# Four-layer graph network: the Tanh layer's destination half summed per node, the attribute split moved into the first layer

**Profiler page.** One profiled execution on the slowest core, in us unless ns is written; L12 is line 12 of the kernel. 1 busy time (PEld: TensorE's weight loads), 2 busy tenths in 40 slices (PEclk: granted clock), 3 DMA queues, 4 the chain that ended last, 5 costly groups with the idle time before them and its releaser, 6 DMA issues. The chain is left out here.

```text
span 17052.5 us, 401574 instructions
## 1 busy us (share of the span) xinstructions
PE 11947.5 (70%) x107269; PEld 8925.0 (52%) x107892; DVE 13417.7 (79%) x28508; ACT 7108.0 (42%) x21970; POOL 10211.0 (60%) x11420
## 2 busy tenths in 40 slices
PE   1555555555508888888888888886738888888888
PEld 0444444444405555555555555554426666666666
DVE  4666666666639999999999999991039999999998
ACT  0454555555414444444444444440013333333333
POOL 3676677777616666666666666650017667676675
PEclk8666666666658888888888888888969999999999
DMA  2555555555531111111111111117931111111111
GB/s 82 98 101 101 101 101 102 101 102 101 97 108 30 30 30 30 30 30 30 30 30 30 30 29 30 30 26 303 407 126 24 23 24 23 23 24 23 23 23 23
DMA packets 2485622, 1153.45 MB, mean 68 GB/s; under 512 B 2058514, under 2 KB 2419839, under 8 KB 2481390
## 3 DMA queue, kind: packets, MB, share of 16 engines
q1 hardware_dynamic: 2148986, 930.33, 22.6%
q0 software_dynamic: 336528, 221.78, 8.6%
HBM read 767.02 MB, written 383.38 MB: 67 GB/s over the span
## 5 line engine op out<-in xcount | busy, mean ns | idle before, releaser
L1261 POOL DMA_INDIRECT w_rows<-table,w_idx x9375 | 8925.3, 952 | 3587.8 <-issue 2745.2
L1557 PE MATMUL w_p_w<-w_w,w_ht 128*128 128x256 f32 x12500 | 2925.4, 390 | 544.0 <-DVE w_prodv L1499 544.0
L1557 PEld LDWEIGHTS w_p_w<-w_w,w_ht 128*128 128x128 f32 x12500 | 2365.4, 193 | 1059.6 <-DVE w_prodv L1499 730.9
L1243 PE MATMUL w_p_deg<-w_hot_lo,w_hot_row 128*128 128x196 bf16 x6250 | 1798.9, 336 | 1483.3 <-DVE w_hot_lo L1201 1476.2
L1765 DVE TENSOR_TENSOR w_prod<-w_p_xe,w_he 128x512 f32<-128x512 f32 x3125 | 2114.3, 677 | 153.2 <-PE w_p_xe L1892 135.2
L1086 ACT ACTIVATE w_dist<-row_iota,w_negrel 128x32 f32<-128x32 f32 x9375 | 2179.7, 315 | 20.6 <-DMA w_pair<-pair_cols 20.6
L1226 ACT CAST w_counts<-w_p_count 128x784 bf16<-128x784 f32 x1875 | 1246.0, 707 | 2072.6 <-PE w_p_count L1244 2010.9
L1770 DVE TENSOR_TENSOR w_prodv<-w_p_wv,w_v 128x384 f32<-128x384 f32 x3125 | 2056.4, 658 | 0.0
L1528 ACT ACTIVATE w_ht<-w_p_h 128x640 f32<-128x640 f32 x1250 | 811.6, 701 | 2588.2 <-PE w_p_h L1549 2588.2
L1244 PE MATMUL w_p_count<-w_hot_lo,w_hot_row 128*128 128x196 bf16 x6250 | 1809.1, 336 | 0.0
L1243 PEld LDWEIGHTS w_p_deg<-w_hot_lo,w_hot_row 128*128 128x128 bf16 x6250 | 831.1, 133 | 1611.0 <-issue 1487.7
(11 more groups left out here) (201 smaller groups left out, 18370.3 us busy)
## 6 DMA issues: line engine op xcount, KB each, us to landing
counts<-w_counts SPq DMA_DIRECT2D x1250, 245.0 KB
d_rows<-counts SPq DMA_DIRECT2D x388, 784.0 KB
w_rows<-table,w_idx POOLq DMA_INDIRECT x9375
w_rel_row<-rel_row SPq DMA_DIRECT2D x625, 120.0 KB
w_edge<-e SPq DMA_DIRECT2D x625, 80.0 KB
w_idx<-src SPq DMA_DIRECT2D x1875, 2.5 KB
w_negrel<-negrel SPq DMA_DIRECT2D x1875, 2.5 KB
w_nodes<-split SPq DMA_DIRECT2D x1875, 2.0 KB
```

The lines of the kernel that those rows point to most:

```text
L1243: nc.tensor.matmul(p_deg[:], hot_row[s2][:, b, :], hot_lo[s2][:, b, :], start=False, stop=False, skip_group_check=True)
L1261: pool.indirect_dma_start(out=rows[:, t, :], out_offset=None, in_=table[0:N, :], in_offset=bass.IndirectOffsetOnAxis(ap=idx[:, t:t + 1], a ...
L1557: last = nc.tensor.matmul(p_w[:, t * 256:(t + 1) * 256], ht[g.slot(2)][:, k, t * P:(t + 1) * P], w2[:, k, :], start=k == 0, stop=k == 1)
```

**Starting point.**

| what | value |
|---|---|
| time, median of 3 | 17061.05 us (17051.3 to 17064.8) |
| the profiled execution | 17054.12 us, span 17052.5 us |
| granted TensorE clock, mean | 0.832 |
| busy over the span | DVE 79%, PE 70%, POOL 60%, PEld 52%, ACT 42% |
| L1261 gathers, per piece | 952 ns, 9375 of them |
| DMA packets | 2485622, of them 2058514 under 512 B |

**Computes.**

```python
xs = concat([x[src, :8], x[dst, :8]])                      # 16 scalars: 8 of the source, 8 of the destination
xv = concat([x[src, 8:].reshape(E, 8, 3), x[dst, 8:].reshape(E, 8, 3)])   # 16 vectors
h = 2 ** 0.5 * relu(emb @ W1 / 10 ** 0.5)                  # emb: 10 attributes per edge
w = (h @ W2 / 4).reshape(E, 7, 16, 8)
s_out, g_out = ...                                         # from xs and the dots of xv with the unit vector
v_out = ... + einsum('eui,euw->ewi', xv, w_vec)            # the sum over u: 8 of the source, 8 of the destination
gates = 1.593 * tanh(g_out)
edge_ftr = concat([1.593 * tanh(s_out), gates[:, :, None] * v_out]) * norm[:, None]
return segment_sum(edge_ftr, dst)
```

**Modification.**

- Layer 1: of the product with the vector weights only the source half stays per edge, as three products over all five tiles. The destination half of the weights is copied by ScalarE, multiplied by the gate and summed by node as 64 further message columns; after the layer, `window_sums` multiplies these sums with the node's own vectors. A ninth column of each sum holds the former `vout`, so that the addition `vsum` falls away.
- Layer 1: the one-hot table of the window gather is built by two ScalarE activations instead of one VectorE comparison; the three dot products are added by one VectorE reduction instead of two GpSimd additions.
- Layer 0: loads, splits and stores the attributes of layers 1 and 3, group by group; `split_embedding` is gone. Row buffers go from two to four.
- Layer 3: the ninth column likewise.
- Index loads have semaphores of their own in layers 0, 1 and 3. Transfers of 125 partitions are split into 112 and 13.

```diff
+def start_halves(eng, out, in_, sem):
+    for a, b in ((0, 112), (112, NP)):
+        eng.dma_start(out[a:b], in_[a:b]).then_inc(sem, 16)
...
 def window_sums(nc, a, layer):
...
+            for c in range(PARTS):
+                dve.wait_ge(turned, c + 1)
+                for bank in range(4):
+                    j0, j1 = 7 * bank, min(7 * bank + 7, PJ)
+                    for k in range(3):
+                        last = vec.tensor_mul(mix[c % 2][:, j0:j1, k, :].rearrange("p j (w u) -> p j w u", u=8),
+                                              p_part[:, c % 2, bank, 0:(j1 - j0) * 64].rearrange("p (j w u) -> p j w u", w=8, u=8),
+                                              spread(ends[:, c * PJ + j0:c * PJ + j1, :, k], [NP, j1 - j0, 8, 8], 2))
+                last.then_inc(taken, 1)
+                dve.wait_ge(taken, c + 1)
+                vec.tensor_reduce(mixed_sum[c % 2][:], mix[c % 2][:].rearrange("p j k (w u) -> p j k w u", u=8), AX.X, ALU.add).then_inc(mixed, 1)
...
 def window_pass_0(nc, a):
...
-        rows = [sb(f"rows{s}", [P, T, D]) for s in range(2)]
+        rows = [sb(f"rows{s}", [P, T, D]) for s in range(UNROLL)]
...
+                    sp.dma_start(idx[s][:], pick(a["src"], k)).then_inc(idx_in[s], 16)
...
+                    sp.dma_start(emb[s][:], pick(a["emb_pack"], k)).then_inc(emb_in[s], 16)
...
-                    free(pool, msg_ready, g, 2)
+                    free(pool, msg_ready, g, UNROLL)
                     pool.nop(nofuse=True)
-                    arrived(pool, loaded, g, LOADS)
+                    arrived(pool, idx_in, g, 16)
...
+                    vec.tensor_copy(emb_parts[s][:, 0, :], emb[s][:]).then_inc(emb_high, 1)
...
+                    vec.tensor_sub(emb_rest[:], emb[s][:], emb_parts[s][:, 0, :]).then_inc(emb_left, 1)
...
+                    vec.tensor_copy(emb_parts[s][:, 1, :], emb_rest[:]).then_inc(emb_mid, 1)
...
+                    vec.tensor_sub(emb_parts[s][:, 2, :], emb_rest[:], emb_parts[s][:, 1, :]).then_inc(emb_low, 1)
...
+                    for layer, rows in EMB.items():
+                        act.dma_start(pick(a["emb_parts"][layer].rearrange("g s e n -> g s (e n)"), k).rearrange("s (p c) -> p s c", p=P),
+                                      emb_parts[s][:, :, at_col:at_col + rows * T]).then_inc(emb_out[s], 16)
...
 def window_pass_3(nc, a):
...
-                    vec.tensor_add(msg[g.slot(2)][:, :, 8:32].rearrange("p t (w k) -> p t w k", k=3), vout[:],
-                                   rv[:].rearrange("p (t k) w -> p t w k", k=3)).then_inc(msg_ready, 1)
+                    vec.tensor_reduce(msg[g.slot(2)][:, :, 8:32].rearrange("p t (w k) -> p t k w", k=3),
+                                      prodv[:].rearrange("p (t k) (w u) -> p t k w u", k=3, u=9), AX.X, ALU.add).then_inc(msg_ready, 1)
...
 class WindowGather:
...
-        self.nc.vector.tensor_scalar(self.hot[g.slot(2)][:], self.rel_row[g.slot(UNROLL)][:], self.a["node_iota"][:, 0:1], None,
-                                     ALU.is_equal).then_inc(self.hot_ready, 1)
+        self.nc.scalar.activation(self.dist[:], self.rel_row[g.slot(UNROLL)][:], ACT.Abs, bias=self.a["minus_node"][:, 0:1]).then_inc(self.dist_ready, 1)
...
+        self.nc.scalar.activation(self.hot[g.slot(2)][:], self.dist[:], ACT.Relu, scale=-1.0, bias=1.0).then_inc(self.hot_ready, 1)
...
 def window_pass_1(nc, a):
...
-                vec.tensor_mul(prodv[:, t, :].rearrange("p (k w u) -> p k w u", w=8, u=16),
-                               spread(p_wv[b].rearrange("p (w u) -> p w u", u=16), [P, 3, 8, 16], 1),
-                               spread(v16[g.slot(UNROLL)][:, t, :, :].rearrange("p u k -> p k u"), [P, 3, 8, 16], 2)).then_inc(wv_used, 1)
+            def vector_products(g):
+                done(dve, wdst_ready, g)
+                free(dve, redv_ready, g, 1)
+                for k in range(3):
+                    last = vec.tensor_mul(prodv[:].rearrange("p t (k w u) -> p k t w u", k=3, w=8)[:, k, :, :, 0:8], p_src,
+                                          spread(v16[g.slot(UNROLL)][:, :, 0:8, k], [P, T, 8, 8], 2))
+                last.then_inc(wv_used, 1)
...
+                    vec.tensor_reduce(x32[g.slot(2)][:, :, 16:32], dots[g.slot(2)][:], AX.X, ALU.add).then_inc(q_ready, 1)
...
-                    vec.tensor_add(vsum[:], vout[:], redv[:].rearrange("p t (k w) -> p t w k", w=8)).then_inc(vsum_ready, 1)
+                    vec.tensor_reduce(redv[:], prodv[:].rearrange("p t (o u) -> p t o u", u=9), AX.X, ALU.add).then_inc(redv_ready, 1)
...
+                    vec.tensor_mul(msg[s2][:, :, 0:SUM1].rearrange("p t (w u) -> p t w u", u=8), wdst[s2][:].rearrange("p t (w u) -> p t w u", u=8),
+                                   spread(gate[s2][:, :, 8:16], [P, T, 8, 8], 3)).then_inc(msg_ready, 1)
...
-                    vec.tensor_reduce(redv[:], prodv[:].rearrange("p t (o u) -> p t o u", u=16), AX.X, ALU.add).then_inc(redv_ready, 1)
+                    vector_products(g)
...
+                    nc.scalar.copy(wdst[g.slot(2)][:], p_dst).then_inc(wdst_ready, 1)
...
-                nc.tensor.matmul(p_wv[b], he[g.slot(UNROLL)][:, t * P:(t + 1) * P], wv[:], start=True, stop=True
-                                 ).then_inc(wv_ready, 1)
+                for t in range(t0, t1):
+                    last = nc.tensor.matmul(p_wv[:, t * P:(t + 1) * P], he[g.slot(UNROLL)][:, t * P:(t + 1) * P], wv[:], start=True, stop=True)
...
-            if layer in EMB:
-                split_embedding(nc, a, layer)
```

More of the change, by code:

```diff
@@ L54 @@
 EMB = {1: EMB1, 3: EMB3}
+EMB_COLS = (EMB1 + EMB3) * T
 SPLIT = 3
+SUM1, MSG1 = 64, 96
 EPS = 1e-5
@@ L292, in _ @@
                 pool.wait_ge(v, steps[0])
-                pool.dma_start(a["split"][layer][0:N, :].rearrange("(p j) d -> p (j d)", p=NP),
-                               parts[:]).then_inc(split_out, 16)
-                pool.wait_ge(split_out, 16)
+                start_halves(pool, a["split"][layer][0:N, :].rearrange("(p j) d -> p (j d)", p=NP), parts[:], split_out)
+                pool.wait_ge(split_out, 32)
             if layer in (0, 1, 3):
-                pool.memset(a["acc_t"][0:D, :], 0.0).then_inc(acc_zero, 1)
+                pool.memset(a["acc_t"][0:MSG1 if layer == 1 else D, :], 0.0).then_inc(acc_zero, 1)
             pool.wait_ge(v, steps[0])
@@ L1007, in window_sums @@
         sem = a["sems"][layer]
-        p_all = ctx.enter_context(nc.psum_tensor(f"f{layer}_sums", [NP, NJ * D], F32))
-        turned, copied = sem("turned"), sem("copied")
+        PARTS, PJ = 4, NJ // 4
+        p_all = ctx.enter_context(nc.psum_tensor(f"f{layer}_sums", [NP, NJ * D], F32)) if layer != 1 else None
+        p_part = ctx.enter_context(nc.psum_tensor(f"f{layer}_part", [NP, 2, 4, 512], F32)) if layer == 1 else None
+        turned, copied, taken, mixed, added = (sem(n) for n in ("turned", "copied", "taken", "mixed", "added"))
@@ L1010, in window_sums @@
+        if layer == 1:
+            mix = [ctx.enter_context(nc.sbuf_tensor(f"f{layer}_mix{s}", [NP, PJ, 3, 64], F32)) for s in range(2)]
+            mixed_sum = [ctx.enter_context(nc.sbuf_tensor(f"f{layer}_mixed{s}", [NP, PJ, 3, 8], F32)) for s in range(2)]
         block = ctx.enter_context(nc.Block())
+        rows = D if layer != 2 else 3 * D
+        nodes = a["acc_t"][:, 0:N].rearrange("d (p j) -> d p j", j=NJ)
         @block.tensor
         def _(pe):
-            rows = 3 * D if layer == 2 else D
@@ L1015, in _ @@
[L1015 to L1018, removed]
+            if layer != 1:
+                for j in range(NJ):
+                    last = nc.tensor.matmul(p_all[:, j * D:(j + 1) * D], nodes[0:rows, :, j], a["stack_d"][0:rows, :], start=True, stop=True)
+                last.then_inc(turned, 1)
+                return
@@ new lines, in _ @@
+            for c in range(PARTS):
+                if c >= 2:
+                    pe.wait_ge(taken, c - 1)
+                for j in range(PJ):
+                    bank, at = j // 7, j % 7 * 64
+                    last = nc.tensor.matmul(p_part[:, c % 2, bank, at:at + 64], nodes[0:SUM1, :, c * PJ + j], a["ident"][0:SUM1, 0:SUM1],
+                                            start=True, stop=True)
+                last.then_inc(turned, 1)
+            for c in range(PARTS):
+                pe.wait_ge(taken, PARTS - 1 + c if c < 2 else PARTS + c - 1)
+                for j in range(PJ):
+                    bank, at = j // 16, j % 16 * D
+                    last = nc.tensor.matmul(p_part[:, c % 2, bank, at:at + D], nodes[SUM1:MSG1, :, c * PJ + j], a["ident"][SUM1:MSG1, SUM1:MSG1],
+                                            start=True, stop=True)
+                last.then_inc(turned, 1)
@@ L1020, in _ @@
         @block.vector
         def _(dve):
-            dve.wait_ge(turned, 1)
-            nc.vector.tensor_copy(a["sums_sb"][:], p_all[:]).then_inc(copied, 1)
-            dve.wait_ge(copied, 1)
+            vec = nc.vector
+            if layer != 1:
```

(79 more changed lines are left out.)

166 lines of the change are left out of this document (96 added, 70 removed).

**Outcome.** Faster: a run takes 3.4% less time than it did.

The changed kernel takes 16,483.32 us (median of four, 16,462.68 to 16,488.04) against 17,059.26 us before: ratio 0.9664, 95% interval 0.9652 to 0.9676. That is 576 us less, where 1,515 were forecast. The profiled execution took 16,482.38 us with a span of 16,480.3.

A forecast was written before the change was run, and what follows sets the result against it. VectorE was taken to pace layer 1, busy 6216 of 6400 us. The terms -875 - 430 - 90 - 95 - 90 + 65 sum to -1515, or 15,550 us, range 15,050 to 16,150.

The forecast's parts named there:

- Layer 1: forecast -875 us: Layer 1: VectorE loses some 6.2 us and gains some 3.8 per group; 8.8 us expected, 1.4 saved in 625 groups.
- three operations in program order: Layer 1: ScalarE gains three operations per group; with TensorE busy 8.4 us, the group was expected at 8.8 us.
- Layer 0: forecast -90 us: Layer 0: closer gathers against four short VectorE operations and some 900 small packets per group beside about 2050; -90 us.
- the gain from earlier indices and more row buffers: Layer 0: earlier indices and four row buffers let gathers follow more closely; counted within the layer's -90 us.
- The passes and the transfers in two halves: Two attribute passes vanish, about -430 us; splitting 125-partition transfers helps setup and node passes, -90 us.
- layer 3 was forecast at -95: Layer 3: loses one addition per group and widens a sum from 960 to 1080; -95 us.
- the fold: After layer 1, per node: 48 products and four 4800-wide sums add about 65 us.
- The prediction's rival for a slower kernel: Small packets add 1.2 us per layer-0 group (+750), ordered waits hold layer 1's old period; about 17,260 us; slower 0.03.

**Why the prediction was right about the direction and wrong about the size.**

**The cause of the gain.** The change makes the kernel 576 us faster (17,059 to 16,483). Of this, 456 us come from layer 1, where VectorE set the pace and lost nearly a quarter of its busy time (6,216 us before, 4,807 after). Another 83 us come from layer 3, where the separate addition is gone, and 52 us from setup, where the 125-partition transfers were cut in two (the wait for the destination rows there fell from 64.3 to 36.1 us); these two parts were not undone on their own. The removal of the two attribute passes is a wash in the first profile (the one taken with the result): 476 us vanish between the layers, and layer 0, which took the work over, grows by 459 us. That this is the move and not another part of the change was shown by undoing it alone on a later occasion: with the passes back, layer 0 took 4,165 us instead of 4,948, the stretches between the layers grew by 466 us, and the kernel was 242 us faster than the changed one. There the change as a whole gained only 328 us. What was forecast and did not come lies in two terms: layer 1 gave 419 us less than forecast, because the one-hot's activations on ScalarE delay the Tanh, and layer 0 cost 549 us more, because the short stores slow the other packets of the DMA engines.

**Layer 1: forecast -875 us, measured -456.** The work on VectorE was counted rightly: the three products came to 582 ns each and the sum to 1,267 ns, where 0.55 and 1.25 us were forecast. The forecast's own terms leave VectorE 7.5 us per group (9.95 less 6.2 plus 3.8) where it wrote about 8; it measured 7.7. The step that failed is the allowance for ScalarE: "three operations in program order", put with TensorE's 8.4 us into a period of 8.8 us per group. The group took 9.5 us. The one-hot's two activations (0.82 and 0.74 us) stand ahead of the Tanh on ScalarE; VectorE needs the Tanh for the gate, TensorE needs the gate for its next product, and later work of ScalarE needs that product: a ring, in which each engine waits for the one before it. VectorE waited 1.56 us per group in it, TensorE 1.0. ScalarE was busy only half of the layer before, and that share hid the ring. With the one-hot alone put back on VectorE (0.38 us there) the layer took 5,233 us, 8.37 per group, some 705 us less than with it on ScalarE on the same occasion: 1.13 of the 1.56 us came back. With the activations behind the Tanh instead, the wait moved to TensorE (1.65 us per group), the granted clock fell from 0.97 to 0.78, and the layer took 7,457 us. So the move of the one-hot lost more than the layer's whole gain of 456: with it on VectorE the layer is 1,161 us shorter than in the first profile of the kernel before, more than was forecast.

The Trainium skill, "ScalarE: Activation LUTs", section "Rules for kernel authors", says that simple operations such as relu, max and add belong on VectorE and not on ScalarE; this trace agrees for the one-hot, 380 to 424 ns on VectorE against 824 and 737 ns on ScalarE. The same page, section "What ACT_TABLE_LOAD costs", gives about 280 ns plus 0.833 ns per element for an activation with a bias per partition, an estimate of 813 ns for 640 elements; the trace has 824.

**Layer 0: forecast -90 us, measured +459.** The prediction saw no engine near full and the DMA engines at 55%, and set some 900 small packets per group, beside 2,050, below the gain from earlier indices and more row buffers. The step that failed is the price of these packets: the sum gave them none that outweighed that gain. Per group 768 stores of 80 or 100 bytes go to HBM; beside them each packet of the main hardware queue took 35.9 ns instead of 25.5, the DMA share went to 0.84, and the index loads landed late. That sets the layer's pace, since GpSimd, 68% busy, had no slack: its five gathers and their issuing fill 6.1 of the 6.73 us per group, and its wait for loads grew from 0.6 to 1.4 us. With the same bytes stored in 128 packets of 540 bytes the layer took 4,293 us, 650 less than on the same occasion with the small ones (4,943), the packet 26.1 ns and the wait 0.8 us. Without VectorE's four operations, but with the small stores, it took 4,899 us: the operations were not the price. The early index loads and four row buffers, from which the gain was to come, gave little: without attributes, but with them, the layer took 4,165 us against 4,209 before (on different occasions). GpSimd had waited for row buffers only 0.08 us per group (7.3 us over 89), and without the attributes its wait for loads was 0.6 us with or without the early indices.

The Trainium skill, "DMA: Bandwidth & Descriptors", section "Specifications", says that transfers need at least 512 bytes for line rate and that smaller ones lead to a read-modify-write. The runs agree in that 540-byte stores cost little; but the counts, which leave in rows of 392 bytes, took 28.3 ns per packet in the kernel before, no more than the 28.7 ns of the 540-byte stores that replaced the short ones, so that being under 512 bytes alone doesn't tell it. Which step inside the DMA engines makes the short stores slow the rest isn't shown here, nor whether it is their size, their number or where they land.

**What was right.** The passes and the transfers in two halves were forecast at -520 us together and gave -528 between the layers and in setup (some 466 of it the passes, by the run that undid them); layer 3 was forecast at -95 and its stretch, with the last node pass, gave -83; the fold was forecast at +65, and the stretch that holds it grew by 38. The prediction's rival for a slower kernel had both mechanisms: small packets that stretch each layer-0 group by 1.2 us (it was 0.73 us in the first profile and 1.2 on the two later occasions), and ordered waits of TensorE and ScalarE that hold layer 1 at its old period. In layer 1 the rival came true by half: the group went from 10.2 to 9.5 us where 8.8 was forecast, so half of the saving was kept, and the sign did not turn.

**What to carry to other kernels.**

Before you move work to an engine that is half idle, look at what that engine does next and who waits for it: here 1.56 us put in front of a short operation that closes a ring cost 1.13 us per group, on an engine that had been busy half of the time. When work is moved into a stage that has DMA room on average, look at the form of the stores as well as their bytes: stored as they lie, the same bytes cost 650 us less here (what a reader pays to put them in order was not measured). Count an engine's issuing and waiting with its busy time: GpSimd, 68% busy, set the pace. And when a pass is removed by moving its work elsewhere, time the stage that took it over; here the two cancelled in the first profile, and the move lost 242 us on a later occasion.

**What the runs showed that was not expected.**

Layer 0 with the small stores took 4,668 us in the first profile and 4,943 to 4,948 in three others, with a DMA share of 0.84 in the first and 0.99 to 1.00 in the others; layer 1, where its code was unchanged, took 5,938 to 5,976 us, and 6,040 in the kernel with the passes back, which stays unexplained. With wide stores or none the share stayed at 0.65 and below. So the one stage near the DMA engines' limit differed between occasions by 6%, where the whole kernel before was only 54 to 65 us longer on the later ones; why is not shown.

The granted TensorE clock in layer 1 differed between the kernels: 0.87 before, 0.97 after, 1.00 (2.4 GHz throughout) with the one-hot on VectorE, where its waits of 1 us for the gate are gone, and 0.78, a mixture with 1.2 GHz, where it waited 1.65 us in each group for the one-hot. The waits alone don't tell it: TensorE waited 0.9 us per group for the gate before (55.5 over 59), about as long as after. TensorE's own work took 8.0 us per group at 1.00 and 9.9 us at 0.78.
